# Attention B: the last unit of a batch sums its heads in two other banks, and the first three parts are turned as q, k, k

### What is the reference?

```python
def attn_b(x, Wq, bq, Wk, bk, Wv, bv, Wo, bo, nrope_freq):    # x: layernorm of the stream
    q, k, v = (x @ W + b for each)       # 4 heads of 64 channels
    # the last 32 channels of a head of q and of k are rotated by position
    score = jnp.einsum('bhqd,bhkd->bhqk', q, k) / jnp.sqrt(64)
    attn = softmax(score, axis=-1)
    out = jnp.einsum('bhqk,bhkd->bhqd', attn, v)
    return out.transpose(0, 2, 1, 3).reshape(B, T, E) @ Wo + bo
```

### What does the change do?

The sums of the last unit of each batch go to the two banks `t`, one head in each, and no longer wait for `y_emptied`; `share_out` of that unit is two instructions of 64 partitions in place of one of 128, and VectorE then raises `y_full` and `y_emptied`. The first part turned is that of q in place of that of k.

```diff
-        parts_order = [("k", 0, 0), ("q", 0, 0), ("k", 0, 1), ("k", 1, 0), ("k", 1, 1), ("q", 1, 0), ("q", 0, 1),
+        parts_order = [("q", 0, 0), ("k", 0, 0), ("k", 0, 1), ("k", 1, 0), ("k", 1, 1), ("q", 1, 0), ("q", 0, 1),
                        ("q", 1, 1)]
...
+        t_keys += [("y", hh) for hh in range(2)]
         ring_t = Ring(sem, "t", [b[:, :] for b in t_banks], t_keys)
...
+        def sums_bank(u, hh):
+
+            bank = ring_t.view(("y", hh)) if u == UNITS - 1 else y_bank
+            return bank[hh * HD:(hh + 1) * HD, :]
...
                 if j == 0:
-                    if not (isinstance(i, int) and UNITS * i + u == 0):
+                    if u == UNITS - 1:
+                        for hh in range(2):
+                            pe.wait_ge(ring_t.emptied(("y", hh)), ring_t.uses(("y", hh), i))
+                    elif not (isinstance(i, int) and UNITS * i + u == 0):
                         pe.wait_ge(y_emptied, UNITS * i + u)
...
+                last = {}
                 for hh in range(2):
                     h = 2 * pair + hh
-                    ins = pe.matmul(y_bank[hh * HD:(hh + 1) * HD, :], v[:, j, h * HD:(h + 1) * HD],
+                    ins = last[hh] = pe.matmul(sums_bank(u, hh), v[:, j, h * HD:(h + 1) * HD],
                                     keys_first(u, hh)[:, :, j, :], start=(j == 0), stop=(j == T - 1))
-                if j == T - 1:
+                if j == T - 1 and u < UNITS - 1:
                     ins.then_inc(y_full, 1)
+                elif j == T - 1:
+                    for hh in range(2):
+                        last[hh].then_inc(ring_t.full(("y", hh)), 1)
...
             def share_out(i, u):
                 key = ("share", u)
-                dve.wait_ge(y_full, UNITS * i + u + 1)
                 dve.wait_ge(ring_b.emptied(key), ring_b.uses(key, i) + 1)
-                dve.tensor_tensor(yt[:, u % 2, :], y_bank[:, :], share_t[:, :], ALU.mult).then_inc(y_emptied, 1)
+                if u < UNITS - 1:
+                    dve.wait_ge(y_full, UNITS * i + u + 1)
+                else:
+                    for hh in range(2):
+                        dve.wait_ge(ring_t.full(("y", hh)), ring_t.uses(("y", hh), i) + 1)
+                if u < UNITS - 1:
+                    dve.tensor_tensor(yt[:, u % 2, :], y_bank[:, :], share_t[:, :], ALU.mult).then_inc(y_emptied, 1)
+                    return
+                for hh in range(2):
+                    own = slice(hh * HD, (hh + 1) * HD)
+                    dve.tensor_tensor(yt[own, u % 2, :], sums_bank(u, hh), share_t[own, :], ALU.mult)\
+                        .then_inc(ring_t.emptied(("y", hh)), 1)
+                for hh in range(2):
+                    dve.wait_ge(ring_t.emptied(("y", hh)), ring_t.uses(("y", hh), i) + 1)
+                dve.sem_inc(y_full, 1)
+                dve.sem_inc(y_emptied, 1)
```

### What did one profiled run look like?

One profiled execution on the slowest core, in us unless ns is written; L12 is line 12 of the kernel. 1 busy time (PEld: TensorE's weight loads), 2 busy tenths in 40 slices (PEclk: granted clock), 3 DMA queues, 4 the chain that ended last, 5 costly groups with the idle time before them and its releaser, 6 DMA issues. The chain is left out here.

```text
span 3321.3 us, 52699 instructions
## 1 busy us (share of the span) xinstructions
PE 3097.1 (93%) x17808; PEld 2475.7 (75%) x17808; DVE 2110.5 (64%) x3650; ACT 1376.8 (41%) x2540; POOL 1126.8 (34%) x1050
## 2 busy tenths in 40 slices
PE   7999989999999998899898898988979999999997
PEld 6778768888888887555555555555558888888886
DVE  5776657745555555878768787687747745555553
ACT  2434333334344333536445364464623334434432
POOL 1212110015777776220302303123010015767765
PEclk9999989999999999999999999999979999999999
DMA  2211132233454453314324243241332234454453
GB/s 64 76 63 38 51 115 84 87 114 88 96 114 99 96 119 74 105 59 132 88 89 126 63 133 92 79 138 58 121 114 94 84 108 90 96 118 96 96 117 45
DMA packets 246935, 309.00 MB, mean 93 GB/s; under 512 B 21056, under 2 KB 204864, under 8 KB 246848
## 3 DMA queue, kind: packets, MB, share of 16 engines
q1 hardware_dynamic: 197696, 240.72, 22.9%
q0 software_dynamic: 49152, 67.14, 11.8%
HBM read 173.57 MB, written 117.44 MB: 88 GB/s over the span
## 5 line engine op out<-in xcount | busy, mean ns | idle before, releaser
L1161 ACT ACTIVATE f_act_out<-f_bank_g 128x512 f32<-128x512 f32 x384 | 229.4, 597 | 905.6 <-PE f_bank_g L94 905.5
L1316 DVE TENSOR_TENSOR f_h<-f_bank_u,f_act_out 128x512 f32<-128x512 f32 x384 | 265.3, 691 | 381.1 <-ACT f_act_out L1161 176.4
L94 PE MATMUL f_bank_o<-f_w_high,f_h_high 128*128 128x256 f32 x1536 | 433.0, 282 | 5.9 <-DVE f_h_low L1321 5.9
L94 PE MATMUL f_bank_o<-f_w_low,f_h_high 128*128 128x256 f32 x1536 | 432.1, 281 | 0.0
L94 PE MATMUL f_bank_o<-f_w_high,f_h_low 128*128 128x256 f32 x1536 | 432.1, 281 | 0.0
L94 PE MATMUL f_bank_g<-f_xt_high,f_w_high 128*128 128x512 f32 x768 | 312.1, 406 | 14.2 <-DVE f_w_low L1012 10.9
L2145 DVE TENSOR_REDUCE b_row_shift<-b_bank_s 128x1 f32<-128x1024 f32 x256 | 310.5, 1213 | 22.9 <-PE b_bank_s L1981 21.5
L1862 ACT ACTIVATE b_prob<-b_bank_s,b_row_shift 128x1024 f32<-128x1024 f32 x256 | 284.5, 1111 | 74.5 <-DVE b_row_shift L2145 74.3
L94 PE MATMUL f_bank_g<-f_xt_high,f_w_low 128*128 128x512 f32 x768 | 301.0, 392 | 0.0
L94 PE MATMUL f_bank_g<-f_xt_low,f_w_high 128*128 128x512 f32 x768 | 300.5, 391 | 0.0
L1110 POOL DMA_INDIRECT f_tok<-xn,f_take_from x256 | 261.3, 1021 | 115.3 <-issue 59.8
(11 more groups left out here) (242 smaller groups left out, 6703.5 us busy)
## 6 DMA issues: line engine op xcount, KB each, us to landing
prob_blocks<-b_blocks_t SPq DMA_DIRECT2D x64, 512.0 KB, 2.6
f_tok<-xn SPq DMA_DIRECT2D x32, 512.0 KB, 4.5
f_raw<-in_L_ffn_Wg SPq DMA_DIRECT2D x32, 512.0 KB, 4.3
f_raw<-in_L_ffn_Wu SPq DMA_DIRECT2D x32, 512.0 KB, 5.5
f_raw<-in_L_ffn_Wd SPq DMA_DIRECT2D x32, 512.0 KB, 7.6
b_prob_t<-prob_blocks SPq DMA_DIRECT2D x128, 128.0 KB, 2.9
a_x<-in_x SPq DMA_DIRECT2D x8, 1024.0 KB, 5.6
x<-a_x SPq DMA_DIRECT2D x8, 1024.0 KB, 4.5
```

Source lines behind the costliest of these rows:

```text
L94: ins = pe.matmul(out, a(k), b(k), start=(first and n == 0), stop=(last and n == total - 1))
L1161: act.activation(act_out[:, f % 2, :], g_bank[f % 2][:, :], ACT.Gelu).then_inc(gelu_done[f % 2], 1)
L1316: dve.tensor_tensor(h[:, f % 2, :], u_bank[f % 2][:, :], act_out[:, f % 2, :], ALU.mult)\
```

### What were the times without the change?

| | before |
|---|---|
| median of 3 runs | 3324.56 us |
| the profiled execution's own time | 3323.26 us |
| its span | 3321.3 us |
| granted TensorE clock, mean | 0.984 |
| TensorE busy | 3097.1 us, 93% of the span |
| VectorE busy | 2110.5 us, 64% |
| ScalarE busy | 1376.8 us, 41% |
| GpSimd busy | 1126.8 us, 34% |

### Faster or slower?

Faster: a run takes 0.6% less time than it did.

| | before | after |
|---|---|---|
| median of 5 runs | 3324.56 us (3319.91 to 3325.33) | 3301.55 us (3299.69 to 3308.67) |
| ratio of the times | 1 | 0.994, 95% interval 0.9929 to 0.9951 |
| the profiled execution's own time | 3323.26 us | 3299.69 us |
| its span | 3321.3 us | 3297.8 us |
| granted TensorE clock, mean | 0.984 | 0.984 |

What follows compares the result with a forecast made beforehand. TensorE was taken to bound attention B at a batch's end. 17.1 + 1.5 less 1 to 2 us gave about 17 us: 3324.6 - 17 = 3307.5 us, range 3300 to 3317.

Steps and rivals of the forecast that it cites:

- the removed wait: Attention B, each batch's end: the last unit's first sum stops waiting for the division before; nearly all of 17.1 us goes.
- the banks of turned probabilities are free earlier: Batch end shown: the last copy out of banks t ends at 1863.67 us, before TensorE arrives from about 1863.95.
- The split division: Last unit of each batch: one more VectorE instruction, about 0.7 us, on the path only behind the last batch.
- The new order: Batch starts: q's copies come one part earlier; of 12.1 us waiting, only the first batch gains, about 1.5 us.
- the wait coming back: Starts of seven batches: the saved wait for q's copies returns ahead of the third scores, since VectorE sets the exponentials' start.
- The feared way to slower: Last unit's sums: two heads' matmuls in separate banks run one after the other, adding 58 us, about 3365; slower given 0.04.

Runs made afterwards that it cites:

- second trace of the change: The whole change, unaltered, run once more beside the kernel before and the filled wait with the new order: 3303.49 us (6 runs), ratio 0.9943 to the kernel before.

### Why was the prediction right?

The prediction was 3307.5 us, 17 us less than before, in a range of 3300 to 3317; measured were 3301.55 and, later, 3303.49 us.

**The main cause is the removed wait.** The last unit of each batch had to wait, before its first sum, until VectorE had divided the sum of the unit before out of the same bank: 17.1 us of TensorE's idle time in 8 batches. The forecast was that the banks of turned probabilities are free earlier and nothing else comes in the way. The trace after has no such wait. From the last copy of turned probabilities to the first row maximum of the next batch it is 36.38 us where it was 38.67; 2.29 us in each of the seven transitions between batches are 16.0 us (where the clock held, every such transition is 2.26 to 2.29 us shorter). With the whole change in place and only this wait put back the kernel took 3320.8 us, 19.2 us more than the change's first measurement and 17.3 us more than its second; with the moved sums alone it took 3307.2 us, 16.9 us less than before.

**The split division costs next to nothing.** One more VectorE instruction of 0.69 us stands in a stretch where VectorE waits for the projections. Only behind the last batch does it show: TensorE waits 1.8 us there, where it had waited 0.8. The steps behind start 0.6 us later. The sum took 1 to 2 us off, without a row that shows them.

**The new order pays in the first batch, a little in the last, and comes back as another wait in those between.** The forecast had a gain in the first batch alone, and in all others the wait coming back, from VectorE working without a gap until the first row maximum. In the kernel before, in the batch whose scores begin near 1900 us, TensorE's waits at the start were these (start, length, engine, operation, and in brackets the wait before it):

```profile
1899.61 0.49 PE L1980 MATMUL b_bank_s<-b_k_both,b_q_high 128*128 128x512 f32 x1 [1.23 <-DMA b_q_low<-b_q_low]
...
1904.14 0.50 PE L1980 MATMUL b_bank_s<-b_k_both,b_q_high 128*128 128x512 f32 x1 [1.98 <-ACT b_prob L1862]
```

and in the same batch after the change:

```profile
1884.98 0.49 PE L1986 MATMUL b_bank_s<-b_k_both,b_q_high 128*128 128x512 f32 x1 [0.71 <-DMA b_q_low<-b_q_low]
...
1890.04 0.80 PE L1986 MATMUL b_bank_s<-b_k_both,b_q_high 128*128 128x512 f32 x1 [2.50 <-ACT b_prob L1868]
```

1.23 + 1.98 = 3.21 us of waiting became 0.71 + 2.50 = 3.21 us. In the first batch, which has no earlier batch's statistics to finish, the wait for q's copies fell from 2.65 to 1.10 us, 1.55 us; 1.5 were forecast. The whole gain there is larger, since a later wait shrinks too: from the first matmul of the projections to the fifth row maximum it was 37.84 us before and 35.39 in the second trace of the change, with the clock whole in the projections of both, and 39.59 us with only the sums moved against 37.12 in the first trace of the change, with the clock at 0.50 in the first 3 us of both: 2.5 us each time. In the last batch the wait for the copies fell from 2.13 to 1.67 us and none came back, which the forecast did not have. So the order is worth about 3 us, not 1.5.

**What the sum left out is the clock.** The idle time did more than pass: in two of the seven transitions in the trace of the kernel before, TensorE's granted clock fell at the end of the wait, to 1.2 GHz for a while, and the sums ran at half speed behind it. Two stretches of the kernel before, the first from the wait into the sums and the second behind it (columns: stretch, its length, busy us and instructions of PE, PEld, DVE, ACT and POOL, granted clock, DMA share, GB/s):

```profile
1586.00:1590.00 4.00, 1.63 (x7) 0.32 (x4) 2.35 (x4) 1.47 (x2) 1.52 (x3) 0.84 0.00 0
1590.00:1594.00 4.00, 4.00 (x20) 1.97 (x18) 0.29 (x1) 1.02 (x1) 0.00 (x0) 0.74 0.02 6
```

and the first sum behind it, 1.09 us where the same matmul takes 0.61 after another batch:

```profile
1589.11 1.09 PE L2010 MATMUL b_bank_y<-b_prob_t,b_v 128*64 128x512 f32 x1 [2.37 <-DVE b_yt L2176]
```

From this sum to the first VectorE instruction on the next projections it was 13.44 us (1589.11 to 1602.55), against 12.04 us (1866.32 to 1878.36) where the clock held: 1.4 us. At the other transition it was 13.61 us, 1.6 us more. A third fall, at the start of the third batch, cost 1.4 us; together they cost 4.4 us in that trace. After the change the clock is whole at all seven places; two of them:

```profile
1584.00:1590.00 6.00, 6.00 (x32) 2.45 (x34) 3.11 (x4) 1.66 (x2) 0.65 (x1) 1.00 0.01 4
...
1852.00:1858.00 6.00, 5.93 (x32) 2.43 (x32) 3.11 (x4) 1.90 (x3) 0.93 (x2) 1.00 0.00 0
```

With the wait kept but filled with 16 useless transposes the kernel took 3317.3 us, 6.7 us less than before, with an interval of 1.7 to 8 us; its trace accounts for 4.9 us in attention B, the three falls above and some idle time. Not all of it stays with the change, since in the change's trace the clock falls at four of the seven later batch starts: the 0.80 us matmul above at 1890.04, behind a wait of 2.50 us, is one, and this stretch behind it:

```profile
1890.00:1893.00 3.00, 2.96 (x10) 2.33 (x11) 2.94 (x4) 1.21 (x2) 2.83 (x3) 0.50 0.00 0
```

In the first trace these falls cost 0.8 us together, in the second trace of the change 3.0. With them the traces add up: from the first matmul of the projections to the last sum, attention B takes 1090.5 us before and 1069.0 and 1069.4 us in the two traces of the change, 21.5 and 21.1 us less. The removed waits are 16.0 us of that and 0.8 in the last batch, the order about 3, the falls 4.4 less 0.8 or 3.0; in the first trace 1.7 us go off again, since its first batch began at the lower clock and that of the kernel before did not. So the forecast's 17 us was the right size for the removed wait; that the total came out near it owes something to luck, since the order was taken at half its worth and the clock left out, against a deduction of 1 to 2 us.

The Trainium skill says, in TensorE: Matmul & The Clock Gate (What's actually happening), that the array's default state is throttled and that activity releases it. The traces agree in the direction: each fall shown here follows a wait of TensorE. That filling the wait ended the falls at that place is likely but not shown: with the wait filled there was none in the 14 transitions of two traces; with the wait unfilled there were two in the kernel before and one with the order alone, but none in the change with the wait put back, of seven each.

**The feared way to slower did not come.** Had the two heads' matmuls, in separate banks, run one after the other, 58 us would have been added. In the trace after they start together at 1852.21 us and the next pass comes 0.45 us later, as before in one bank. The Trainium skill (TensorE: Matmul & The Clock Gate, Part 3: Packing small matmuls) puts this overlap down to the part of the array that a matmul uses; the trace agrees in that one bank or two made no difference here.

**What stays open.** The new order alone measured 7.7 us, with an interval of 3.3 to 10 us, more than the 3 us or so that its trace and the other comparisons give: it took 1.7 us off the kernel with the filled wait, and 3.7 us (3307.2 to 3303.5) or 5.6 us (to 3301.6) off the one with the moved sums. Its trace lies 5.7 us below that of the kernel before, of which 2.5 us are in attention B and 2.6 behind it, in work that the order does not touch. That stretch differs between executions of one kernel. The matmuls of the expert gate, in the two traces of the change itself:

```profile
2411.55 3.96 PE L447 MATMUL b_bank_s<-gate,b_prob 128*128 128x16 f32 x32
...
2412.06 6.85 PE L447 MATMUL b_bank_s<-gate,b_prob 128*128 128x16 f32 x32
```

In the first the granted clock rose during them, in the second it was 0.50 throughout. In the trace of the kernel before they took 6.85 us too, with the order alone 3.92, with the filled wait 3.86. Whether such differences make up the rest of the medians' 7.7 and 6.7 us would take more than one trace of each kernel, and is not shown. Why the clock falls in one batch and not in the next, which does the same work at the same distances, was not found out.

### What carries over to other kernels?

A buffer shared by consecutive units can cost its whole emptying time at a place where no other work is left to fill it; if two banks of another use are idle just there, lending them removes the wait without any new memory. Before counting a second gain, follow the engine that the next stage waits for: TensorE's wait for the copies turned into a wait for the exponentials, in the batch shown to the hundredth of a microsecond, since VectorE set the pace. An idle stretch of TensorE can cost more than its length, by the clock behind it, and with one stretch removed the clock can still fall behind the next. Before explaining a gain of a few microseconds, see in which stretch of the trace it lies: two executions of one kernel differed by 2.9 us in a stretch that the change does not touch.

### What did the runs show of the hardware that was not expected?

Behind a wait of 2.37 us TensorE's granted clock fell in two of seven batches that were otherwise alike, which cost 1.4 and 1.6 us on top of the wait; in the other batches the same wait cost nothing more. In the trace of the order alone it fell behind this wait in one batch of seven, in that of the change with the wait put back in none. With that wait filled, and q taken first, the clock fell at six of seven batch starts, behind waits of about 2.5 us for the exponentials; with the sums moved and k taken first it fell at the starts of batches 1, 3 and 5, behind waits of 2.0 us, and of none between, to 0.50 to 0.53 in the stretches shown.

Sixteen transposes whose result nobody reads, 1.96 us of TensorE's time in each of seven batches, made the kernel 6.7 us faster than leaving it idle there, with an interval of 1.7 to 8 us.
